# Perceiver block on eight cores: q from fp16 parts, side work behind V, seven laid pairs

**Trace summary.** How to read it: one execution, slowest core, us unless ns; L and a number is a source line. 1 busy time by engine, 2 the same in 40 slices (tenths; PEclk the granted TensorE clock), 3 DMA queues, 4 the chain that set the end, 5 groups by cost and what they waited for, 6 DMA issues and landing times.

```text
span 526.7 us, 17483 instructions; the slowest of 8 cores (519.8 to 526.7 us)
## 1 busy us (share of the span) xinstructions
PE 494.8 (94%) x7559; PEld 367.0 (70%) x7559; DVE 369.7 (70%) x469; ACT 375.0 (71%) x505; POOL 305.8 (58%) x266
## 2 busy tenths in 40 slices
PE   2989999999999999999999999999999889989986
PEld 1336777777767776777777767777777678868856
DVE  4895777778777877787777777777777754655433
ACT  3757878777877777777777787778777778734930
POOL 0705767667676766666666676667667777830000
PEclk9998999999999999999999999999999999997978
DMA  8783000000100010001000000000000000000000
GB/s 228 250 292 110 2 26 8 2 13 2 31 2 11 4 33 1 12 2 33 1 2 11 13 3 2 12 2 2 2 12 2 2 3 2 3 1 1 2 0 7
DMA packets 6126, 15.20 MB, mean 29 GB/s; under 512 B 914, under 2 KB 3490, under 8 KB 5794
## 3 DMA queue, kind: packets, MB, share of 16 engines
q1 hardware_dynamic: 6050, 14.09, 8.6%
HBM read 14.02 MB, written 0.07 MB: 27 GB/s over the span
## 4 chain that ended last, share of the span: by engine, by line
PE 66%; DVE 23%; ACT 6%; issue 3%; DMA 1%; POOL 0%; SPq 0%; ACTq 0%; DVEq 0%
PE ps L490 16%; PE ps L444 11%; PE ps L455 7%; DVE v_sb L1084 6%; DVE m_part L1065 6%; PE ps L507 5%; PE ps L511 4%; PE ps L509 4%; PE ps L470 4%; ACT v_sb L841 3%; DVE ps L1105 3%; PE ps L526 2%; DVE k_lo L1058 2%; PE ps L433 2%; ACT p_hi L876 2%
## 5 line engine op out<-in xcount | busy, mean ns | idle before, releaser
L1318 POOL TENSOR_TENSOR p_lo<-p_raw,p_hi 128x512 f16<-128x512 f32 x247 | 291.5, 1201 | 145.1 <-ACT p_hi L876 145.1
L1065 DVE TENSOR_REDUCE m_part<-ps 128x2 f32<-128x1024 f32 x128 | 155.6, 1223 | 65.7 <-PE ps L455 65.7
L861 ACT ACTIVATE p_raw<-ps 128x1024 f32<-128x1024 f32 x128 | 131.6, 1028 | 38.0 <-issue 33.0
L876 ACT ACTIVATE p_hi<-ps 128x1024 f16<-128x1024 f32 x128 | 130.5, 1019 | 0.0
L507 PEld LDWEIGHTS ps<-v_sb,p_hi 128*128 128x128 f16 x1024 | 93.0, 98 | 15.4 <-issue 13.2
L507 PE MATMUL ps<-v_sb,p_hi 128*128 128x65 f16 x1024 | 100.8, 193 | 0.6 <-POOL p_lo L1318 0.5
L509 PE MATMUL ps<-v_sb,p_hi 128*128 128x64 f16 x1024 | 100.3, 192 | 0.0
L511 PE MATMUL ps<-v_sb,p_lo 128*128 128x65 f16 x1024 | 100.1, 194 | 0.0
L509 PEld LDWEIGHTS ps<-v_sb,p_hi 128*128 128x128 f16 x1024 | 93.9, 97 | 0.1
L511 PEld LDWEIGHTS ps<-v_sb,p_lo 128*128 128x128 f16 x1024 | 93.9, 97 | 0.0
L444 PE MATMUL ps<-wv_hi,ctx_hi 128*128 128x128 f16 x512 | 89.1, 219 | 0.0
(11 more groups left out here) (172 smaller groups left out, 768.8 us busy)
## 6 DMA issues: line engine op xcount, KB each, us to landing
stage<-in_ctx SPq DMA_DIRECT2D x8, 512.0 KB, 10.6
stage<-in_w SPq DMA_DIRECT2D x2, 2048.0 KB, 12.1
wqk_raw<-in_wqk SPq DMA_DIRECT2D x8, 256.0 KB, 4.4
wv_raw<-in_wv SPq DMA_DIRECT2D x8, 128.0 KB, 3.2
wo_raw<-in_wo SPq DMA_DIRECT2D x8, 128.0 KB, 2.1
aqk_T<-in_aqk SPq DMA_DIRECT2D x1, 512.0 KB, 14.4
avo_T<-in_avo SPq DMA_DIRECT2D x1, 512.0 KB, 15.7
x_sb<-in_x SPq DMA_DIRECT2D x1, 256.0 KB, 3.5
```

The costliest lines, as they stand in the source:

```text
L861: copy(p_raw[:, s:s + 2, :, :].rearrange("p k h q -> p h k q"), ps[:, first:first + 2, :].rearrange("p h (k q) -> p h k q", k=2), ACT.Exp, ...
L876: copy(p_hi[:, s:s + 2, :, :].rearrange("p k h q -> p h k q"), ps[:, first:first + 2, :].rearrange("p h (k q) -> p h k q", k=2), ACT.Exp, ...
L1065: nc.vector.tensor_reduce(m_part[:, j, t, :], ps[:, bank:bank + 2, :], AX.X, ALU.max) \
L1318: nc.gpsimd.tensor_tensor(p_lo[:, s % NP, :, :].rearrange("p h q -> p (h q)"), p_raw[:, s % NX, :, :].rearrange("p h q -> p (h q)"), p_hi[ ...
```

**Old kernel.**

| what | value |
| --- | --- |
| time, median of 3 runs | 526.32 us (524.59 to 527.26) |
| the profiled execution's own time | 528.45 us |
| its span, slowest core (core 4) | 526.7 us |
| spans of the 8 cores | 519.8 to 526.7 us |
| PE busy | 494.8 us (94%) |
| DVE busy | 369.7 us (70%) |
| ACT busy | 375.0 us (71%) |
| POOL (GpSimd) busy | 305.8 us (58%) |
| chain that ended last | PE 66%, DVE 23%, ACT 6% |

**Reference program.**

```python
x = x + cross_attention(layernorm(x), ctx, ctx, w_q, w_k, w_v, w_o)   # 16 heads of 64, 256 queries, 4096 keys
x = x + hyperbolic_attention(layernorm(x), wq, wk, wv, wo)
x = x + experts(layernorm(x), Wg, bg, W1, b1, W2, b2)                 # one of 8 experts a row

# cross_attention
q, k, v = query @ w_q, ctx @ w_k, ctx @ w_v
attn = softmax(q @ k.T / 8)
out = (attn @ v) @ w_o
```

**Patch.**

- q of steps 2 to 7 is projected by six fp16 matmuls, from high and low parts of the normalised x and of its weights, in place of two fp32 ones; the weight split of q goes with that of k.
- From step 1 on, DVE reduces the second maxima of a period in two halves, one a bank; V waits for the first half alone.
- The fourth P V slot of periods 0 to 6, and the side projections (turned output, output, q), come behind V on PE. On DVE the side work comes behind the low part of V.
- Pair 2 is laid too (7 pairs a step in place of 6), and the last step lays as the others do.
- The rows of maxima are made by two matmuls in SIDE at the end of the step before, not from the first bias of the step.

```diff
-OT_IN, Y_IN, SPLIT_V_IN, SPLIT_K_IN, Q_IN = 1, 2, 3, 2, 5
+OT_IN, Y_IN, SPLIT_V_IN, SPLIT_K_IN, Q_IN = 2, 3, 3, 1, 5
...
-        LAID = tuple(range(4, PAIRS, 2))
+        LAID = tuple(range(2, PAIRS, 2))
         def laid(n, pair):
-            return n < STEPS - 1 and pair in LAID
+            return pair in LAID
...
+            def project_split_q(n, bank):
+                pe.wait_ge(s_wkl, n + 1)
+                pe.wait_ge(s_xsl, 1)
+                for c in range(NC):
+                    for i, (w, y) in enumerate(((w_hi, x_hi), (w_lo, x_hi), (w_hi, x_lo))):
+                        mm = pe.matmul(ps[:, bank, 0:TQ], w[:, n % 2, 0, c, :], y[:, c, :],
+                                       start=(c == 0 and i == 0), stop=(c == NC - 1 and i == 2))
+                mm.then_inc(s_q, 1)
...
+            def rows_of_max(n, bank):
+                pe.wait_ge(s_mr, n + 1)
+                for h in range(2):
+                    mm = pe.matmul(ps[:, bank, h * TQ:(h + 1) * TQ], of_head[:, h, :], q_max[:, n % 2, :],
+                                   start=True, stop=True)
+                mm.then_inc(s_bias, 1)
...
             def burst(n, q):
...
+                maxima(2 * q, n + 1, MX)
                 if q == 0:
                     begin(n)
-                    bias(n, 1).then_inc(s_bias, 1)
-                    bias(n, 0)
-                maxima(2 * q, n + 1, MX)
...
             def step(n):
...
-                    pv_before(n, q)
-                    pe.wait_ge(s_red, (n + 1) * NU + 2 * q + 2)
-                    if q == OT_IN and n > 0:
-                        turn_output(n - 1, SIDE)
-                    if q == Y_IN and n > 0:
-                        project_o(n - 1, SIDE)
-                    if q == Q_IN and n + 2 < STEPS:
-                        project_q(n + 2, SIDE)
                     if q == PERIODS - 1:
+                        early = 4
+                        pv_before(n, q)
                         max_rows(n + 1)
-                    project_v(q, n, MX)
+                        project_v(q, n, MX)
+                        rows_of_max(n + 1, SIDE)
+                    else:
+                        early = 3
+                        pv_before(n, q, range(early))
+                        pe.wait_ge(s_half, n * KCH + q + 1)
+                        project_v(q, n, MX)
+                        if n > 0 and q in (OT_IN, Y_IN) or q == Q_IN and n + 2 < STEPS:
+                            pe.wait_ge(s_red, (n + 1) * NU + 2 * q + 2)
+                        if q == OT_IN and n > 0:
+                            turn_output(n - 1, SIDE)
+                        if q == Y_IN and n > 0:
+                            project_o(n - 1, SIDE)
+                        if q == Q_IN and n + 2 < STEPS:
+                            project_split_q(n + 2, SIDE)
+                    pv_before(n, q, range(early, 4))
...
             def maxima(u, n, bank):                      # DVE
...
+                if t == 1 and n > 0:
+                    nc.vector.tensor_reduce(m_part[:, j, t, 0:1], ps[:, bank, :], AX.X, ALU.max).then_inc(s_half, 1)
+                    nc.vector.tensor_reduce(m_part[:, j, t, 1:2], ps[:, bank + 1, :], AX.X, ALU.max) \
+                        .then_inc(s_red, 1)
...
                     if laid(n, 2 * q + 2):               # DVE
                         lay(n, 2 * q + 2)
-                    if q == 0 and n > 0:
-                        take_output(n - 1)
-                        normalise(n - 1)
+                    if (n, q) == (0, 3):
+                        split_x()
+                    if q == EXPERTS_IN[last] + 1:
+                        split_experts(n)
+                    take_v(q, n, LAST_V[q % 2] if last else MX)
                     if q == Y_IN + last and n > 0:
                         add_output(n - 1, SIDE)
                     if q == Q_IN and n + 2 < STEPS:
                         take_q(n + 2, SIDE)
+                    for s in range(4 * q, 4 * q + 4):
+                        if low_by_dve(n * SLOTS + s):
+                            low_p(n, s)
+                    if q == 0 and n > 0:
+                        take_output(n - 1)
+                    if q == 1 and n > 0:
+                        normalise(n - 1)
                     if q == SPLIT_V_IN + 1 and n + 1 < STEPS:
                         split_v(n + 1)
                     if q == SPLIT_K_IN + 1 and n + 2 < STEPS:
                         split_k(n + 2)
-                    if q == EXPERTS_IN[last] + 1:
-                        split_experts(n)
-                    for s in range(4 * q, 4 * q + 4):
-                        if low_by_dve(n * SLOTS + s):
-                            low_p(n, s)
-                    if not last:
-                        take_v(q, n, MX)
```

More of the change, by code:

```diff
@@ L61 @@
 AHEAD = 2
-OT_IN, Y_IN, SPLIT_V_IN, SPLIT_K_IN, Q_IN = 1, 2, 3, 2, 5
-FILLED, TAIL_FILLED = 4, 10
+OT_IN, Y_IN, SPLIT_V_IN, SPLIT_K_IN, Q_IN = 2, 3, 3, 1, 5
+FILLED, TAIL_FILLED = 7, 13
 LOW_BY_DVE = (3,)
@@ L125, in perceiver @@
         by_max = sb("by_max", [P, P], FP16)
+        of_head = sb("of_head", [P, 2, P], FP16)
         v_sb = sb("v_sb", [P, NV, CS, 2, OW], FP16)
@@ L137, in perceiver @@
         wqk_raw = sb("wqk_raw", [P, 2, 2, NC, P])
-        wk_hi = sb("wk_hi", [P, 2, NC, P], FP16)
-        wk_lo = sb("wk_lo", [P, 2, NC, P], FP16)
+        w_hi = sb("w_hi", [P, 2, 2, NC, P], FP16)
+        w_lo = sb("w_lo", [P, 2, 2, NC, P], FP16)
+        wk_hi, wk_lo = w_hi[:, :, 1, :, :], w_lo[:, :, 1, :, :]
+        x_hi = sb("x_hi", [P, NC, TQ], FP16)
+        x_lo = sb("x_lo", [P, NC, TQ], FP16)
         wv_raw = sb("wv_raw", [P, 2, NC, P])
@@ L227, in perceiver @@
         s_qh = sem("s_qh")
+        s_xsh = sem("s_xsh")
+        s_xsl = sem("s_xsl")
         s_ql = sem("s_ql")
@@ L236, in perceiver @@
         s_red = sem("s_red")
+        s_half = sem("s_half")
         s_mz = sem("s_mz")
@@ L479, in scores @@
                     pe.wait_ge(s_laid, n * len(LAID) + LAID.index(pair) + 1)
-                elif pair > 1:
+                else:
                     bias(n, pair)
-                elif pair == 1:
-                    pe.wait_ge(s_rows, n + 1)
                 banks = SCORE_BANKS[pair % 2]
@@ L499, in pv @@
                     at_least(pe, s_or, n)
+                if g == 0:
+                    pe.wait_ge(s_rows, 1)
                 if s % CS == 0:
@@ L513, in pv, with pv_before @@
                 mm.then_inc(s_pv, 1)
-            def pv_before(n, q):
-                for s in range(4):
+            def pv_before(n, q, slots=range(4)):
+                for s in slots:
                     g = (n * PERIODS + q - 1) * 4 + s
@@ L564, in burst @@
                     pe.wait_ge(s_red, (n + 1) * NU)
-                    pe.wait_ge(s_mr, n + 1)
+                    at_least(pe, s_rows, n and n + 1)
                 if q == OT_IN + 1:
@@ L620, in last_step @@
                     if q == OT_IN + 1:
+                        pe.wait_ge(s_rows, n + 1)
                         turn_output(n - 1, SIDE)
@@ L652, in _ @@
             max_rows(0)
+            rows_of_max(0, ACC)
             for n in range(STEPS - 1):
@@ L817, in split_k @@
                 at_least(act, s_k, (n - 1) * KCH)
-                copy(wk_hi[:, n % 2, :, :], wqk_raw[:, n % 2, 1, :, :], ACT.Copy, scale=WS).then_inc(s_wkh, 1)
+                both = slice(0 if n > 1 else 1, 2)
+                copy(w_hi[:, n % 2, both, :, :], wqk_raw[:, n % 2, both, :, :], ACT.Copy, scale=WS).then_inc(s_wkh, 1)
             def split_v(n):
@@ L826, in take_q @@
                 act.wait_ge(s_q, n + 1)
-                copy(q_hi[:, n % 3, :], ps[:, bank, 0:TQ], ACT.Copy).then_inc(s_qh, 1)
+                copy(q_hi[:, n % 3, :], ps[:, bank, 0:TQ], ACT.Copy, scale=1.0 / WS if n > 1 else 1.0) \
+                    .then_inc(s_qh, 1)
             def take_k(j, n, bank):
@@ L863, in exponentials, with take_rows @@
                      ACT.Exp, scale=XSCALE).then_inc(s_exp, 2)
-            def take_rows(n):
+            def take_rows(n, bank):
                 act.wait_ge(s_bias, n + 1)
                 at_least(act, s_laid, n * len(LAID))
-                first = SCORE_BANKS[1][0]
-                copy(minus_max[:, :, :], ps[:, first:first + 2, 0:TQ], ACT.Copy).then_inc(s_rows, 1)
+                copy(minus_max[:, :, :].rearrange("p h q -> p (h q)"), ps[:, bank, :], ACT.Copy).then_inc(s_rows, 1)
             def high_parts(n, pair):
@@ L882, in step @@
                 for q in range(PERIODS):
-                    if q == 0:
-                        take_rows(n)
                     exponentials(n, 2 * q)
@@ L889, in step @@
                     exponentials(n, 2 * q + 1)
[L890 to L893, removed]
                     if q == PERIODS - 1 and n + 1 < STEPS:
@@ L899, in step @@
                         split_k(n + 2)
+                    if (n, q) == (0, 2):
+                        copy(x_hi[:, :, :], xnT[:, :, :], ACT.Copy).then_inc(s_xsh, 1)
```

(37 more changed lines are left out.)

**Predicted.** It took PE and DVE, handing each other the period, as the bound. Gains of 2.4 and 0.4 us less 0.8 made net 2.0 us a step, 14 us in seven, last step even: 512 us, range 505 to 521.

**Effect.** Faster: a run takes 2.9% less time than it did.

The changed kernel takes 511.0 us against 526.3 us before, 0.971 of it (95% interval 0.968 to 0.974). Ratios here, and the two times given for the first experiment, are of undisturbed runs alone; now and then, and in four of the first experiment's six, a run had one die held at a lower clock.

A forecast was written before the change was run, and what follows sets the result against it.

The forecast's parts named there:

- eight periods at 0.3: In each of a full step's eight periods about 0.3 us is won, 2.4 us a step.
- 0.4 for smaller terms: The q projection in fp16 and the lost bias give about 0.4 us more a step.
- a cost of 0.8: Seventh lay, and normalise and doubled weight split not fitting DVE's idle time, hold up second maxima: some 0.8 us a step.
- PE and DVE hand a period to each other: In a step before the change, PE and DVE hand each other the period, shown as 6.45 us, about 0.35 us waiting.
- PE alone ends last after it: In a period after the change, PE's 6.1 us ends last, against 6.0 us for DVE's loop.
- the fourth P V slot fills PE while V is read out: Behind V, the fourth P V slot occupies PE during V's readout; no size of its own was given.
- DVE's loop without the weight split: DVE's part of a period: 6.45 less 0.58 for the split, plus 0.15 for halving the reduction, 6.0 us.
- the weight split ahead of V: On DVE, the 0.58 us split moves from ahead of V to behind it, where DVE idles before the next reduction.
- PE's own part: PE's work in a period, estimated at 6.09 us for 13,856 columns, from 1.35 us for V's 3,072.
- The last step was taken as even: In the last step, where lays replace biases, neither gain nor loss was expected.

The follow-up runs named there:

- the first experiment: The changed kernel with the fourth P V slot of every period put back ahead of V; measured 516.5 and 518.4 us.

**Why the prediction came out where it did.**

The prediction gave 512 us with a range of 505 to 521, and the change made it 511.0. Its sum was 2.0 us in each of seven steps (eight periods at 0.3, 0.4 for smaller terms, a cost of 0.8); a steady step became 2.30 us shorter (55.17 to 52.87). It was right that PE and DVE hand a period to each other before the change and that PE alone ends last after it: PE's share of the chain that ended last went from 66% to 87%. It also said that the fourth P V slot fills PE while V is read out, but took the size of the gain from DVE's loop without the weight split. Several of the steps behind that sum were wrong.

**The main cause: PE's idle gap behind V is filled.** V's PSUM bank must be copied out by ACT (0.61 us) and DVE (0.70 us) before the next maxima go there. PE had 1.29 us of K for the 1.41 us until then, and waited in every period. The change puts the fourth P V slot and the small projections into that gap, and it can do so since V waits for only half of the reduction. From K's first matmul to the next maxima it took 1.58 us, and takes 1.39. With the slot alone put back ahead of V, plain periods went from 6.27 us back to the 6.45 us that they had before, and a step grew by 0.73 us. With the reduction whole again a step grew by 2.01 us. With this order and the halves alone in the old kernel a step fell by 1.0 us, and the time to 0.988 of before; the rest of the 2.30 comes from the other terms below.

**The step that failed: the weight split ahead of V.** The prediction named the 0.58 us of the weight split, which the chain of waits (from each wait back to the work that ended last before it) shows just ahead of V's low part, as what the change takes out of each period, and put DVE's loop at 6.0 us without it. Only two periods of eight have a weight split there, and one in which DVE has no side work at all took the same 6.45 us. With DVE's side work put behind V in the old kernel and nothing else done, the period that had V's weight split stayed at 6.45 us, with ACT's copy of V in the chain where the split had been, and the kernel went to 538.2 us, 1.022 of before, as the output, and what DVE reads of the projections, then held up the next reduction. With normalise and the splits put back ahead of V in the changed kernel the time was still 512.5 us. The chain of waits names the later of two paths: the weight split ended at 175.03 us, and ACT's copy of V, which V's low part needs as well, at 174.99. Taking work out of one leaves the other.

**The size of a plain period's gain.** Said: 0.3 us, as PE's own part would be 6.09 us by columns. Measured: 0.18 us, down to 6.27 us. PE's part is 6.27 us: its starts show no wait in such a period. Each change between matmuls of all 128 rows and pairs of 64 rows costs time that a count of columns leaves out (below).

**The 0.8 us set against it.** Said: normalise and the doubled weight split don't fit into DVE's idle time behind V and hold up the second maxima. In the old kernel the order on DVE alone made a step grow by 1.9 us, though not by the weight splits: no period behind one grew. In the changed kernel it is nowhere: the period behind normalise takes 6.26 us and the one behind the split 6.49, of which 0.22 is the turned output on PE. The change parts normalise from the copy of the output by a period, and both instructions got shorter where they now stand: normalise's product 0.42 us, where it was 1.15, and the split of twice the weights 0.68, where the half took 0.67.

**Terms that were small, or missing.** The 0.4 us set down for the fp16 q and the lost bias were about right: the six matmuls of q hold PE 0.65 us, where the fp32 ones held it 0.94, and a lost bias is 0.22 us. Left out was the way from the last period of a step to the first of the next. It fell from 7.13 to 6.34 us, but 0.37 us of that is one P V slot that now stands ahead of it, in the stretch before. With four slots in it, it takes 6.71 us, so 0.42 us is won. With the rows of maxima again made by biases at the start of the step 0.43 us came back. With the output again taken ahead of V (and that period's fourth slot too) 0.58 us came back, 0.18 of it the slot's. Each alone takes back the whole 0.42, so this gain needs both.

The last step was taken as even, while it gained 1.4 us (34.41 to 33.03). Seven biases of 0.22 us on PE are gone there, 1.5 us, and the lays of 1.22 us that stand for them on DVE are not in its chain of waits. One wait of 0.5 us came in: PE stands from 426.7 to 427.24 for an exponential that ACT starts only behind its copy of the turned output.

Per step, then, the 2.4 us for eight periods measured 1.7 (0.18 in each of seven, 0.42 at the boundary), the 0.4 measured 0.5, and the cost of 0.8 didn't come; these make 2.2 of the 2.30. A gain taken too large, a cost that was not there and the last step's 1.4 us partly made up for each other. The time was well forecast, in part by luck; the reason that gave the gain its size was not the one that the runs show.

**Not settled.** The output wasn't taken ahead of V with three slots left ahead of V in that period, nor were rows and output undone together; that each alone takes back the boundary's gain is read with the slot's 0.37 us added. The last step's gain is read from the traces alone.

**What to carry to other kernels.**

Before crediting the instruction that the chain of waits names, look at a stretch that has no such instruction: if it takes as long, a second path is just as late. Where PE waits for a PSUM bank to be read out, move matmuls that need no such bank behind the one that fills it, and let that one start as soon as the bank that it overwrites is free, here by reducing the two banks one after the other. Before adding up what two parts of a change give, see whether undoing either one takes back the whole. A step's gain is worth summing by its odd periods (boundary, side work) as carefully as by its plain ones.

**What the runs showed of the hardware.**

**DVE and GpSimd hold each other up on some instructions.** Normalise's product reads two operands from SBUF. Before, it was issued while GpSimd was making low parts of P, which are read from SBUF too (timeline; GpSimd's two run until 151.72 + 2.27 = 153.99):

```profile
151.72 2.27 POOL L1318 TENSOR_TENSOR p_lo<-p_raw,p_hi 128x512 f16<-128x512 f32 x2 [1.38 <-ACT p_hi L876]
...
153.12 1.15 DVE L1119 TENSOR_TENSOR o_norm<-o_acc,o_rcp 128x256 f32<-128x256 f32 x1
```

and ends 0.28 us behind them. After, it starts while GpSimd waits for ACT, takes 0.42 us, and GpSimd's next one takes 1.29 us in place of a median of 1.16:

```profile
156.72 0.42 DVE L1167 TENSOR_TENSOR o_norm<-o_acc,o_rcp 128x256 f32<-128x256 f32 x1
...
156.86 1.29 POOL L1367 TENSOR_TENSOR p_lo<-p_raw,p_hi 128x512 f16<-128x512 f32 x1 [0.87 <-ACT p_hi L908]
```

The weight split of V shows the same two lengths, 0.67 us before and 0.415 after. The Trainium skill, page "SBUF — State Buffer", section "Who interferes with whom", says that a DVE instruction with two SBUF inputs contends with a GpSimd instruction that reads SBUF, and that issue order decides who blocks. The trace agrees for DVE behind GpSimd, 1.15 us in place of 0.42; in the other order GpSimd's instruction is only 0.13 us longer.

**Changing between whole and paired matmuls costs PE about 0.1 us.** In the changed kernel PE's starts show no wait in a plain period, so they tell what each matmul holds it for. A pair of 512 columns holds it for 0.23 us when pairs of 64 rows follow (163.32 to 163.55), and for 0.31 us when whole ones follow (152.32 to 152.63); a whole one of 512 columns for 0.21 (150.04 to 150.25), and for 0.31 when a pair follows (150.25 to 150.56, shown above). That last one isn't the wait for V's bank, whose low part ended at 150.33 (149.64 + 0.69).

```profile
163.32 0.39 PE L471 MATMUL ps<-k_hi,q_hi 64*128 64x512 f16 x2
163.55 0.27 PE L504 MATMUL ps<-q_hi,k_hi 64*128 64x256 f16 x2
```

```profile
152.32 0.38 PE L471 MATMUL ps<-k_hi,q_hi 64*128 64x512 f16 x2
152.63 0.20 PE L523 MATMUL ps<-v_sb,p_hi 128*128 128x65 f16 x1
```

Two such changes a period make 0.18 us, as much as lies between the 6.09 us by columns and the 6.27 us measured. That the two agree so well is in part chance, as the columns are only a rough measure: 36 P V matmuls of 64 or 65 columns take 1.11 us (152.63 to 153.74), 0.48 ns a column, and V takes 0.43. The Trainium skill, page "TensorEngine Tiling (Array Packing)", section "Key Properties", says that changing the tiling mode drains TensorE. The trace agrees, with 0.08 to 0.10 us each time.
